# Selective scan: order of the turned parts and place of the first diagonals and exponentials, with two waits changed in other layers

**Profile.** One profiled execution on the slowest core, in us unless ns is written; L12 is line 12 of the kernel. 1 busy time (PEld: TensorE's weight loads), 2 busy tenths in 40 slices (PEclk: granted clock), 3 DMA queues, 4 the chain that ended last, 5 costly groups with the idle time before them and its releaser, 6 DMA issues. The chain is left out here.

```text
span 2966.4 us, 46338 instructions
## 1 busy us (share of the span) xinstructions
PE 2736.8 (92%) x18066; PEld 1918.2 (65%) x18066; DVE 1461.1 (49%) x2492; ACT 994.5 (34%) x2212; POOL 150.8 (5%) x302
## 2 busy tenths in 40 slices
PE   8788978999998989699999979789999988999899
PEld 4666965666666579457667769646676753766445
DVE  4473234777777330345444462344454433999500
ACT  2342225666664213322222212222222224666200
POOL 1002021100010010100000010200000000000000
PEclk9999999999999989899999989999999999999999
DMA  9235852111111039321111027321111010222000
GB/s 302 87 113 188 299 192 66 44 30 44 30 30 47 1 129 321 108 74 45 65 64 43 33 113 257 115 89 48 60 64 64 33 37 6 74 71 72 32 1 14
DMA packets 96792, 259.99 MB, mean 88 GB/s; under 512 B 18916, under 2 KB 44232, under 8 KB 89048
## 3 DMA queue, kind: packets, MB, share of 16 engines
q1 hardware_dynamic: 85512, 240.17, 24.3%
q0 software_dynamic: 3840, 10.49, 1.1%
q10 hardware_dynamic: 7248, 6.65, 0.7%
HBM read 236.13 MB, written 21.14 MB: 87 GB/s over the span
## 5 line engine op out<-in xcount | busy, mean ns | idle before, releaser
L2183 DVE TENSOR_REDUCE buf<-acc 128x1 f32<-128x1024 f32 x128 | 150.7, 1219 | 365.5 <-PE acc L2077 365.5
L2152 ACT ACTIVATE buf<-acc,buf 128x1024 f32<-128x1024 f32 x128 | 142.7, 1115 | 363.4 <-DVE buf L2183 363.4
L2071 PE MATMUL acc<-buf 128*128 128x512 f32 x512 | 238.9, 610 | 21.5 <-DMA buf<-in_ctxT 18.0
L356 PE MATMUL acc<-buf 128*128 128x256 f32 (+4 forms) x768 | 228.1, 492 | 14.7 <-PEq L86 14.7
L2097 PE MATMUL acc<-buf 128*128 128x256 f32 x1024 | 231.7, 379 | 1.5 <-ACT buf L2162 1.5
L2097 PEld LDWEIGHTS acc<-buf 128*128 128x128 f32 x1024 | 190.7, 190 | 25.7 <-issue 1.9
L356 PEld LDWEIGHTS acc<-buf 128*128 128x128 f32 (+2 forms) x768 | 133.3, 192 | 111.5 <-issue 103.3
L2199 DVE COPY buf<-acc 128x1024 f32<-128x1024 f32 x128 | 156.1, 1220 | 91.6 <-PE acc L2086 91.6
L2528 ACT ACTIVATE buf<-acc,buf 128x512 f32<-128x512 f32 x256 | 172.6, 686 | 75.0 <-DVE buf L2562 75.0
L2562 DVE TENSOR_REDUCE buf<-acc 128x1 f32<-128x512 f32 x256 | 159.0, 683 | 76.3 <-PE acc L2440 76.3
L2071 PEld LDWEIGHTS acc<-buf 128*128 128x128 f32 x512 | 93.5, 193 | 126.4 <-issue 101.6
(11 more groups left out here) (393 smaller groups left out, 4390.8 us busy)
## 6 DMA issues: line engine op xcount, KB each, us to landing
buf<-in_L_ffn_W SPq DMA_DIRECT2D x52, 1024.0 KB, 6.6
buf<-in_ctx SPq DMA_DIRECT2D x48, 768.0 KB, 4.5
buf<-in_ctxT SPq DMA_DIRECT2D x64, 512.0 KB, 5.5
buf<-in_L_ffn_w SPq DMA_DIRECT2D x36, 704.0 KB, 5.8
buf<-state_rows SPq DMA_DIRECT2D x32, 512.0 KB, 3.6
buf<-in_ctxT SPq DMA_DIRECT2D x96, 128.0 KB, 5.6
buf<-in_L_ffn_w SPq DMA_DIRECT2D x18, 640.0 KB, 6.4
buf<-in_ctxT SPq DMA_DIRECT2D x32, 256.0 KB, 5.2
```

Source lines behind the costliest of these rows:

```text
L356: ins = pe.matmul(banks[n % nbanks][rows(r), 0:w], lhsT, rhs, start=(k == 0), stop=(k == len(pairs) - 1))
L2071: pe.matmul(acc_s[y][:, halves(h)], q0[:, b, 2 * r:2 * r + 2, :], ct0[x][:, halves(h)], start=True, stop=False)
L2152: act.activation(probs[u % 4][:, :], acc_s[u % 2][:, :], ACT.Exp, bias=negmax[:, u % 4:u % 4 + 1], accum_out=total[:, u % 4:u % 4 + 1]).th ...
L2183: dve.tensor_reduce(negmax[:, u % 4:u % 4 + 1], acc_s[u % 2][:, :], AX.X, ALU.max, negate=True).then_inc(max_ready, 1)
```

**Old kernel.**

| | us |
|---|---|
| time before, median of 3 runs (2982.39 to 2988.68) | 2983.4 |
| the profiled execution's own time | 2968.25 |
| its span in the trace | 2966.4 |
| TensorE busy | 2736.8 (92%) |
| VectorE busy | 1461.1 (49%) |
| ScalarE busy | 994.5 (34%) |
| 64 scans (L2926), busy; idle before them | 146.4; 14.6 |

**Reference program.**

```python
x = x + _L1_ffn_ref(_layernorm(x), ...)    # top-1 of 8 experts
x = x + _L2_attn_ref(_layernorm(x), ...)   # linear recurrence
x = x + _L3_attn_ref(_layernorm(x), ...)   # selective scan
...
def _L1_ffn_ref(x, router_W, router_b, W1, b1, W2, b2):
    ...
    h = jax.nn.relu(jnp.einsum('bsd,edf->besf', x, W1) + b1[:, None, :])
    y = jnp.einsum('besf,efd->besd', h, W2) + b2[:, None, :]
    out = jnp.einsum('bse,besd->bsd', gates, y)
...
def _L2_attn_ref(...):
    Bu = jnp.einsum('hd,bld->blh', B_norm, x.astype(B_norm.dtype))
    _, h = jax.lax.associative_scan(_binop, (Lam, Bu), axis=1)
    y = jnp.einsum('oh,blh->blo', C, h).real + D * x
...
def _mamba_forward(x, ...):                # L3_attn, 512 channels, 16 states
    ...
    x_dbl = u @ x_proj_w
    delta, b, c = jnp.split(x_dbl, [D_INNER, D_INNER + D_STATE], axis=-1)
    delta = jax.nn.softplus(delta @ dt_proj_w + dt_proj_b)
    a = -jnp.exp(A_log)
    def step(h, inp):
        u_t, d_t, b_t, c_t = inp
        h = jnp.exp(d_t[:, :, None] * a) * h + d_t[:, :, None] * b_t[:, None, :] * u_t[:, :, None]
        y_t = jnp.einsum('bds,bs->bd', h, c_t)
        return (h, y_t)
    ...
```

**Modification.** In the preparing stage of the selective scan the second step product moves ahead of the first two turns; two PSUM banks hold turned parts, the second laid over the banks of the projection; the last part is copied by VectorE. The buffers for diagonals and exponentials live through both stages; VectorE makes the first set of diagonals, ScalarE the first two exponentials, in the preparing stage. `e` and `p` hold half as much and are used twice. In the recurrence the loads of the first experts are issued behind the loads for the next stage. In the top-1 experts the up bias has a semaphore of its own and is issued before the down weights.

```diff
@@ lru
             def on_sync(sync):
-                chip.first_experts.load(sync)
                 sync.wait_ge(driven, 4)
                 chip.load_far(sync, ahead)
+                chip.first_experts.load(sync)
                 chip.wait_far(sync)
@@ routed_experts
-                    to_up, to_down = loads_of(x, e, Wup, Wdn, b_up, b_dn)
+                    to_up, to_bias, to_down = loads_of(x, e, Wup, Wdn, b_up, b_dn)
                     for dst, src in to_up:
                         sync.dma_start(dst, src).then_inc(up_in[x], 16)
+                    if bias:
+                        wait_past(sync, hid_ready, (n - 1) * M)
+                        for dst, src in to_bias:
+                            sync.dma_start(dst, src).then_inc(chip.up_bias_in[x], 16)
...
                         if bias:
-                            act.wait_ge(down_in[x], i * (16 * n_down) + 16 * n_down)
+                            act.wait_ge(chip.up_bias_in[x], i * 16 + 16)
                             wait_past(act, down_filled, n)
@@ selective_scan, preparing stage
-            e, p, du = (ib(P, C, T) for _ in range(3))
+            du = ib(P, C, T)
+            e, p = ([ib(P, 2, HALF) for _ in range(2)] for _ in range(2))
...
-                acc_x, acc_z = ([st.psum(P, HALF) for _ in range(n)] for n in (2, 3))
-                acc_turn = st.psum(P, 4, 2, P)
+                acc_z = [st.psum(P, HALF) for _ in range(3)]
+                acc_turn = [st.psum(P, 4, 2, P) for _ in range(2)]
+                acc_x = [acc_turn[1][:, 2 * n:2 * n + 2, :, :].rearrange("p j y d -> p (j y d)") for n in range(2)]
...
                         pe.wait_ge(du_ready, q + 1)
-                        if q:
-                            pe.wait_ge(copied, q)
+                        if q == 1:
+                            pe.wait_ge(low_ready, 2 * C + 2)
+                        if q >= 2:
+                            pe.wait_ge(copied, q - 1)
...
                     ins.then_inc(rows_turned, 1)
+                    step(1)
                     turn(0)
                     turn(1)
-                    step(1)
+                    pe.wait_ge(exp_done, 2 * C)
+                    idle_products(chip, pe, acc_z[0], 10)
                     turn(2)
-                    idle_products(chip, pe, acc_z[0], 4)
                     turn(3)
...
+                    def first_decays(c):
+                        act.activation(decay[c][:, :, 1:S], delta[:, c, :].rearrange("p (b s) -> p b s", s=S)[:, :, 1:S],
+                                       ACT.Exp, scale=A[:, 0, c:c + 1])
...
-                    keep_turned(0)
-                    keep_turned(1)
                     exponents(1)
                     logarithm(2)
                     logarithm(3)
-                    for q in range(2, 4):
-                        keep_turned(q)
+                    keep_turned(0)
+                    keep_turned(1)
+                    act.wait_ge(du_ready, 3)
+                    for c in range(2):
+                        first_decays(c)
+                    keep_turned(2)
...
                         for q in (2 * h, 2 * h + 1):
                             finish(q)
+                        if h == 0:
+                            for x in range(2):
+                                dve.memset(decay[x][:, :, 0:1], 0.0)
+                            dve.wait_ge(rows_ready, 1)
+                            for j in range(NT):
+                                dve.tensor_scalar(diag[0][:, j, :], ident[:, :], brows[:, j, 0:1], None, ALU.mult)
+                    dve.wait_ge(turned, 4)
+                    dve.tensor_copy(turned_to(3), acc_turn[1][:, :, :, :]).then_inc(last_copied, 1)
@@ selective_scan, scan stage
-                diagonals(0)
                 for m in range(ROUNDS):
                     for y in range(2):
-                        decays(2 * m + y)
+                        if m:
+                            decays(2 * m + y)
```

More of the change, by code:

```diff
@@ L44, in __init__ @@
         self.moved = self.routed = 0
+        self.up_bias_in = [nc.alloc_semaphore(f"up_bias_in_{n}") for n in range(2)]
         self.slots_cleared = nc.alloc_semaphore("slots_cleared")
@@ L1064, in routed_experts @@
              rest_filled, rest_done, first_added, added, earlier_written, all_written) = st.sems(14)
-            n_up, n_down = (UP, 2 if last < P else 1) if gated else (UP, 3)
+            n_up, n_down = (UP, 2 if last < P else 1) if gated else (UP, 2)
             if shared:
@@ L1388, in loads_of @@
             return ([(Wup[x][0][:, :, 0:HID], w["w1"][one].rearrange("o p k n -> p (o k) n")),
-                     (Wup[x][1][:, :, 0:HID], w["w3"][one].rearrange("o p k n -> p (o k) n"))],
+                     (Wup[x][1][:, :, 0:HID], w["w3"][one].rearrange("o p k n -> p (o k) n"))], [],
                     [(Wdn[x][:, 0:FULL, :], w["w2"][one].rearrange("o p k n -> p (o k) n")),
@@ L1412, in loads_of @@
             return ([(Wup[x][0][:, :, :], w["W1"][one].rearrange("o p k n -> p (o k) n"))],
-                    [(b_up[x][:, :], w["b1"][one].rearrange("o p m -> p (o m)")),
-                     (Wdn[x][:, :, :], w["W2"][one].rearrange("o p k n -> p (o k) n")),
+                    [(b_up[x][:, :], w["b1"][one].rearrange("o p m -> p (o m)"))],
+                    [(Wdn[x][:, :, :], w["W2"][one].rearrange("o p k n -> p (o k) n")),
                      (b_dn[x][:, :], w["b2"][one].rearrange("o d -> (o d)").partition_broadcast(P))])
@@ L2643, in selective_scan @@
         Wo = sb(P, C, D)
+        diag = [sb(P, NT, P) for _ in range(2)]
+        decay = [sb(P, B, S) for _ in range(2)]
         early = es.enter_context(ExitStack())
@@ L2691, in selective_scan, with turned_to @@
             low, bc = ib(P, C, T), ib(2 * NS, T)
-            e, p, du = (ib(P, C, T) for _ in range(3))
+            du = ib(P, C, T)
+            e, p = ([ib(P, 2, HALF) for _ in range(2)] for _ in range(2))
             with Stage(chip) as st:
-                acc_x, acc_z = ([st.psum(P, HALF) for _ in range(n)] for n in (2, 3))
-                acc_turn = st.psum(P, 4, 2, P)
+                acc_z = [st.psum(P, HALF) for _ in range(3)]
+                acc_turn = [st.psum(P, 4, 2, P) for _ in range(2)]
+                acc_x = [acc_turn[1][:, 2 * n:2 * n + 2, :, :].rearrange("p j y d -> p (j y d)") for n in range(2)]
                 acc_rows = st.psum(P, NT, 2 * NS)
                 (projected, low_ready, filled, magnitude, exp_done, links, raised, log_done, du_ready, turned, copied,
-                 rows_turned, kept) = st.sems(13)
+                 last_copied, rows_turned, rows_ready, kept) = st.sems(15)
                 block = st.block()
+                def turned_to(q):
+                    h = q // 2
+                    if q % 2 == 0:
+                        return xn[:, 4 * h:4 * h + 4, :].rearrange("p j (y d) -> p j y d", d=P)
+                    return xnT[:, :, halves(h)].rearrange("p y (j d) -> p j y d", d=P)
                 @block.sync
@@ L2738, in turn @@
                         pe.wait_ge(du_ready, q + 1)
-                        if q:
-                            pe.wait_ge(copied, q)
+                        if q == 1:
+                            pe.wait_ge(low_ready, 2 * C + 2)
+                        if q >= 2:
+                            pe.wait_ge(copied, q - 1)
                         for j in range(4):
                             for y in range(2):
-                                ins = pe.transpose(acc_turn[:, j, y, :], du[:, 2 * r + y, tile(4 * h + j)], ident[:, :])
+                                ins = pe.transpose(acc_turn[q % 2][:, j, y, :], du[:, 2 * r + y, tile(4 * h + j)], ident[:, :])
                         ins.then_inc(turned, 1)
@@ L2771, in exponents @@
                         for m in range(C):
-                            n, em = h * C + m, e[:, m, halves(h)]
+                            n, em = h * C + m, e[m // 2][:, m % 2, :]
                             act.wait_ge(filled, n + 1)
+                            if h and m % 2 == 0:
+                                act.wait_ge(du_ready, m // 2 + 1)
                             act.activation(delta[:, m, halves(h)], acc_z[n % 3][:, :], ACT.Identity, bias=dtb[:, m:m + 1])
@@ L2780, in logarithm @@
                         h, r = q // 2, q % 2
-                        to, pm = (t[:, 2 * r:2 * r + 2, halves(h)] for t in (du, p))
+                        to, pm = du[:, 2 * r:2 * r + 2, halves(h)], p[r][:, :, :]
                         act.wait_ge(raised, q + 1)
@@ L2785, in keep_turned @@
                     def keep_turned(q):
-                        h, r = q // 2, q % 2
                         act.wait_ge(turned, q + 1)
[L2788 to L2792, removed]
+                        act.copy(turned_to(q), acc_turn[q % 2][:, :, :, :]).then_inc(copied, 1)
+                    def first_decays(c):
+                        act.activation(decay[c][:, :, 1:S], delta[:, c, :].rearrange("p (b s) -> p b s", s=S)[:, :, 1:S],
```

(21 more changed lines are left out.)

**Estimate beforehand.** The prediction took the program as one long serial run of stages on one core; 9 us (scan), 5.5 (recurrence) and 3 to 3.5 (top-1 experts) made about 18, so 2983.4 - 18 = 2965 us, range 2958 to 2974.

**After the run.** Change in run time: -0.49%.

The kernel takes 2967.73 us after the change (median of 5 runs, 2965.86 to 2973.17), against 2984.35 us before on the same chip (5 runs). The ratio is 0.9951, with a 95% interval of 0.9936 to 0.9966, so 14.6 us are saved, with 10 to 19 us in the interval. The kernel is faster; the time lies in the forecast range, 2.7 us above the forecast value.

A forecast was written before the change was run, and what follows sets the result against it.

The forecast's parts named there:

- The second step product ahead of the turns: Selective scan, preparing stage: product no longer behind two turned parts and their copy, so the second half comes 3.2 us earlier.
- The last part in a bank of its own: Selective scan, end of preparing stage: last part no longer waits for a copy and behind idle products, about 2.9 us.
- no wait for the first diagonals: Selective scan, before the first driving products: TensorE's idle time shrinks from 3.88 us to about 1.7 us.
- the whole scan term: Selective scan: all savings up to the first scans together, 8 to 10 us, say 9; the scans keep their pace.
- The clock as the strongest way to a slower kernel: Selective scan: TensorE gets the lower clock for its first ten units, 35 us more, about 3000 us; slower 0.02.
- The small bias ahead of 6 MB of weights: State recurrence: read-out starts about 6 us earlier, at the first half's results, and nearly all is kept, 5.5 us.
- The up bias ahead of the down weights: Top-1 experts: ScalarE and TensorE no longer idle for the down weights' load group, 3 to 3.5 us.
- The sum: Whole kernel: savings in selective scan, recurrence and top-1 experts together, about 18 us.

The follow-up runs named there:

- the filled gaps: The whole change plus idle products in TensorE's gaps at the end of the scan's preparing stage (12 instead of 10, then 2 and 3 more); one run, 2963.38 us.

**Why the prediction was nearly right, and where it was not.**

The main cause of the 14.6 us is shown: half of it, about 8 us, comes from the selective scan's start. With that part alone the kernel took 0.998 of the time before (0.9968 to 0.9992), and the stretch from the first projection to the third scan fell from some 96 us to 87 and 89 us. There the second step product no longer waits behind two turned parts, the last part no longer for a copy, and the scan's first products no longer for diagonals. A further 6 us come from the recurrence, about 2 us from the top-1 experts, both read from the traces; timed alone, each of these two parts moved the kernel by some 3 us, within the noise.

- *The second step product ahead of the turns, 3.2 us:* right. It follows the turn of the rows after 0.60 us, and 3.80 us before.
- *The last part in a bank of its own, 2.9 us, and no wait for the first diagonals, 2.2 us:* the last turn starts 2.39 us after the third and no longer 5.17, which is 2.8 us, and the idle time ahead of the scan's driving products fell from 3.88 to 1.65 us, both as forecast. In the execution of after the last turn ran at the lower clock, 1.95 us for 1.09, and the driving products partly, 5.38 us for 3.81 (a granted 0.70 around them). So the whole scan term, with the first projection left out, was 8.2 us, for the 9 forecast. With the scan part alone the clock stayed up, and it was 10.6 us; with idle products in the gaps it was 10.5.
- *The clock as the strongest way to a slower kernel, 35 us:* the lower clock was granted, but only around the last turn and the first driving products. It cost 2.4 us there (0.86 and 1.57) against the execution with the full clock.
- *The small bias ahead of 6 MB of weights, 5.5 us:* right, and a little small: the stretch is 31.5 us in every execution with it and 36.7 to 38.6 without. The read-out's wait fell from 11.02 to 5.17 us; another 1.3 us, which the forecast didn't have, were won as the read-out's products ran at the lower clock for less of their time. The later expert weights cost nothing that can be seen; the capacity experts, the layer behind, were as slow where the weights came early (32.2 us from their gathering products to the first down product) as where they came late (32.3 us).
- *The up bias ahead of the down weights, 3 to 3.5 us in the first round:* this step failed. It was read from an execution in which ScalarE's copy followed the gathering products at once (0.04 us), so that the wait for the loads was the last one. In the traces of the whole change, of its three parts and of the filled gaps that copy came 4.5 to 6.2 us late, and the wait for the loads had all but gone (ScalarE then stood idle for 1.44 to 1.66 us ahead of its first activation, 7.19 in the execution before): with only this part, and in both experiments without it, the first down product started 11.9 us behind the gathering products (11.05 with the whole change, 13.1 with the gaps filled as well). The gain came in the later rounds, to which the forecast gave nothing: 98.1 us from the first down product to the last with the bias moved, 99.6 in the two experiments without, 101.5 in the execution before. That some 2 of the 3 to 3.5 us came in all the same is luck, as they came from elsewhere.
- *The sum, 18 us:* it came out at 14.6 us, and the stretches add up to 15.8. What is missing are some 1.5 us in the top-1 experts and 1 us in the scan, and the recurrence gave 0.5 us more than forecast; the remaining 1.2 us are within the interval of 10 to 19 us. With such an interval, a time 2.7 us from the forecast is in part luck too.

**What to carry to other kernels.**

A wait seen in one execution is worth its length only if nothing else would end as late; look in a second execution whether the engine's other inputs came early by chance in the first (here a copy, 0.04 us behind its products once and 4.5 to 6.2 us behind them five times), and price the step by the later one. A small transfer that gates the next step belongs ahead of megabytes that nobody needs yet, on a semaphore of its own (the wait for such a bias fell from 11.02 to 5.17 us). Work that waits only for constants or early results can move into the idle time of the stage before, and idle products in TensorE's short gaps may be a cheap guard against the lower clock: in one execution each, the stretch of the scan's start, without the first projection, was 66.7 us with them, and without them 66.6 us where the clock stayed up and 69.1 where it fell.

**What was not expected of the hardware.**

The same instructions with the same idle times got two clocks: the last turn of the scan's preparing stage took 1.95 us at a granted 0.52 in one execution and 1.09 us at 1.00 in another.

In five of six traces ScalarE's copy in the top-1 experts started 4.5 to 6.2 us after the modelled end of the TensorE products that it waits for. In four of the five its idle time ahead of the copy is nearly the same, 15.75 to 15.78 us, though the distance from the products varies more, 5.95 to 6.2 us; so it isn't shown that the end of the products is what came late. And the first expert of the capacity layer was stretched from 19.9 to between 28.9 and 32.3 us, between its gathering products and its first down product, with TensorE, VectorE and ScalarE waiting for each other in turn. Both lie in stretches in which GpSimd issues indirect stores, but it issued the same stores in the execution before, which had neither. No run shows the cause; it stays open.
